# VectorE's order within a pass: masked Gram behind the residual, state update ahead of the routing's totals

### What is the reference?

```python
def step(W, inp):
    xt, vt = inp
    y = xt @ W.T
    err = y - vt
    gW = scale * (err.T @ xt)
    return (W - eta * gW, y)
...
top_p, top_i = jax.lax.top_k(probs, TOP_K)
top_p = top_p / (jnp.sum(top_p, axis=-1, keepdims=True) + EPS)
...
for e in range(E):
    out = out + x @ expert_w[e] * gate[:, e:e + 1]
out = (out / acc[:, None]).reshape(B, S, H)
...
xn = _layernorm(x, axis=-1)
s = _L0_attn_ref(xn, L0_attn_W0, L0_attn_Wkv, L0_attn_bkv, L0_attn_eta)
g = _silu(_L0_ffn_ref(xn, L0_ffn_router_w, L0_ffn_router_b, L0_ffn_expert_w))
x = x + s * g
```

### What does the change do?

In a pass, the second factor, the fourth factor and the residual come ahead of the masked Gram, which came first; and in passes with routing the state's update comes directly behind the reciprocal of the denominator, and no longer behind the reciprocal of the total.

```diff
             for k in range(1, LAST_ITER):
...
-                if chunk(k + SQUARE):
-                    masked_gram(k + SQUARE)
                 if chunk(k - 1 + SQUARE):
                     second_factor(k - 1 + SQUARE)
                 if chunk(k - 1 + PROD4):
                     fourth_factor(k - 1 + PROD4)
                 residual(k)
+                if chunk(k + SQUARE):
+                    masked_gram(k + SQUARE)
                 for g in group_after(k, MARKED):
                     mark(g)
...
                 for g in routed:
                     one_over_denominator(g)
+                if routed:
+                    update(k)
                 for j in fresh:
                     mean_and_variance(j)
...
                 for g in routed:
                     one_over_total(g)
-                if routed:
-                    update(k)
                 for g in routed:
                     gate_factor(g)
```

### Where does the old version spend its time?

One profiled execution on the slowest core, in us unless ns is written; L12 is line 12 of the kernel. 1 busy time (PEld: TensorE's weight loads), 2 busy tenths in 40 slices (PEclk: granted clock), 3 DMA queues, 4 the chain that ended last, 5 costly groups with the idle time before them and its releaser, 6 DMA issues.

```text
span 297.0 us, 9640 instructions; the slowest of 8 cores (292.3 to 297.0 us)
## 1 busy us (share of the span) xinstructions
PE 267.3 (90%) x2800; PEld 255.6 (86%) x2800; DVE 252.6 (85%) x1174; ACT 183.9 (62%) x682; POOL 208.0 (70%) x478
## 2 busy tenths in 40 slices
PE   6389999999999999999999999999999898999920
PEld 6378999999999999989999899989998898999820
DVE  0798566889999989998999989998989998888995
ACT  1325567666767676667777676767666676665420
POOL 3045362486868876798769785997679987877683
PEclk9685799999999999999999999999999999999995
DMA  3899700000000000000000000000000000000000
GB/s 90 245 302 319 264 2 3 1 2 3 1 11 3 11 2 11 2 10 4 1 12 2 10 3 12 1 11 3 10 3 11 2 2 11 12 7 7 8 1 18
DMA packets 4658, 10.67 MB, mean 36 GB/s; under 512 B 1664, under 2 KB 3328, under 8 KB 3712
## 3 DMA queue, kind: packets, MB, share of 16 engines
q1 hardware_dynamic: 4176, 9.44, 10.3%
q10 hardware_dynamic: 432, 0.63, 0.8%
HBM read 9.02 MB, written 1.05 MB: 34 GB/s over the span
## 4 chain that ended last, share of the span: by engine, by line
PE 55%; DVE 31%; issue 6%; POOL 3%; DMA 2%; ACT 1%; DVEq 0%; POOLq 0%
PE e_bank L1227 17%; PE chain_bank L1193 10%; DVE prod L855 5%; PE chain_bank L1207 4%; PE t_bank L1112 3%; DVE total L915 3%; PE factor_bank L1170 3%; DVE acc L921 3%; PE power_bank L1156 3%; PE factor_bank L1164 3%; DMA x_all<-x_rows 2%; PE power_bank L1145 2%; DVE state_vr L844 2%; PE chain_bank L1201 2%; DVE stats L781 2%
## 5 line engine op out<-in xcount | busy, mean ns | idle before, releaser
L1227 PE MATMUL e_bank<-w_hi,xt_lo 128*128 128x256 f16 x256 | 68.6, 274 | 0.0
L408 POOL TENSOR_TENSOR pair<-prod 128x256 f32<-128x256 f32 x62 | 46.8, 755 | 27.1 <-DVE prod L855 27.1
L1227 PE MATMUL e_bank<-w_lo,xt_hi 128*128 128x256 f16 x256 | 65.1, 273 | 0.0
L1227 PE MATMUL e_bank<-w_hi,xt_hi 128*128 128x256 f16 x256 | 64.8, 276 | 0.0
L376 POOL TENSOR_TENSOR xt_lo<-xt,xt_hi 128x256 f16<-128x256 f32 x64 | 42.8, 669 | 26.2 <-ACT xt L574 24.1
L568 ACT ACTIVATE xt_hi<-t_bank 128x256 f16<-128x256 f32 x64 | 24.5, 383 | 46.5 <-PE t_bank L1112 46.5
L1193 PE MATMUL chain_bank<-state_vr,xt 128*128 128x80 f32 x256 | 44.9, 272 | 6.6 <-DVE state_vr L844 5.5
L1193 PEld LDWEIGHTS chain_bank<-state_vr,xt 128*128 128x128 f32 x256 | 38.8, 195 | 11.0 <-DVE state_vr L844 10.6
L855 DVE TENSOR_TENSOR prod<-z_raw,gate 128x512 f32<-128x512 f32 x62 | 43.3, 700 | 0.1
L555 ACT ACTIVATE xs<-x_all,shift,root 128x256 f32<-128x256 f32 x64 | 37.9, 596 | 2.0 <-DVE shift L740 1.5
L562 ACT ACTIVATE z_raw<-e_bank 128x512 f32<-128x512 f32 x64 | 37.6, 588 | 0.6 <-PE e_bank L1227 0.5
(11 more groups left out here) (117 smaller groups left out, 850.0 us busy)
## 6 DMA issues: line engine op xcount, KB each, us to landing
x_all<-x_rows SPq DMA_DIRECT2D x7, 1024.0 KB, 16.6
x_all<-x_rows SPq DMA_DIRECT2D x1, 768.0 KB, 4.5
out_rows<-z_sum SPq DMA_DIRECT2D x12, 64.0 KB, 1.7
w_raw<-experts ACTq DMA_DIRECT2D x1, 512.0 KB, 7.7
x_all<-x_rows SPq DMA_DIRECT2D x1, 256.0 KB, 7.1
out_rows<-z_sum SPq DMA_DIRECT2D x8, 32.0 KB, 1.5
state_raw<-state_t ACTq DMA_DIRECT2D x1, 80.0 KB, 7.1
bias_eta<-bias ACTq DMA_DIRECT2D x1, 24.5 KB, 4.6
```

Of the source, the lines that this page charges most:

```text
L408: nc.gpsimd.tensor_tensor(pair[:, j % 3].rearrange("p e c -> p (e c)"), prod[:, j % 3, 0:half].rearrange("p e c -> p (e c)"), prod[:, j % ...
L1227: ins = nc.tensor.matmul(bank[:, own, :], x, w[:, own, :], start=(piece == 0), stop=(piece == PIECES - 1), skip_group_check=True)
```

### What were the times without the change?

| what | value |
|---|---|
| median of 3 runs | 299.69 us (299.6 to 300.38) |
| the profiled execution, its own time | 298.83 us |
| its span, slowest core (all cores 292.3 to 297.0) | 297.0 us |
| TensorE matmul busy | 267.3 us, 90% |
| VectorE busy | 252.6 us, 85% |
| GpSimd busy | 208.0 us, 70% |
| ScalarE busy | 183.9 us, 62% |
| chain that ended last: TensorE, VectorE | 55%, 31% of the span |
| L844 state update, idle before it | 8.5 us, for L1207 of TensorE |
| L1193 weight loads, idle before them, for L844 | 10.6 us |

### What did the forecast say?

The prediction took TensorE as nearly always busy, released once a pass by VectorE. Routing counted nothing; 2.4 us for first guesses, perhaps a little for the square, less some earlier-state gain, made 1.8 us: 301.5 us, range 298.6 to 303.2.

### What happened to the run time?

The edit cost 0.61% of the run time.

The changed kernel takes 300.75 us (median of 20 runs, 299.6 to 301.62), the kernel before 298.99 us (median of 20 runs). The ratio is 1.0061, with a 95% interval of 1.0044 to 1.0077: slower by 0.6%, or 1.8 us. One run of the kernel before, at 312.98 us, was a disturbed one, as were a few in the experiments (in one of 314.7 us two cores showed a granted TensorE clock of 0.87 and 0.88, where the others had 0.92 to 0.98), and such runs are left out of the ratios.

What follows compares the result with a forecast made beforehand.

Steps and rivals of the forecast that it cites:

- The state comes about 0.6 us earlier in passes with routing, and nothing is gained.: Passes computing routing totals: state about 0.6 us earlier, but TensorE then waits at the third factor's product; nothing counted gained.
- Between two second factors VectorE loses one masked Gram and gains another, so its time stays.: VectorE around passes computing routing totals: one masked Gram leaves, another enters between two second factors; no change in time.
- The delay of the masked Gram's square: All passes: a later masked Gram may cost its square a little too; no separate size given.
- Seven passes with first guesses lose 0.34 us each, 2.4 us.: Seven passes computing the normalization's first guesses: masked Gram between residual and update delays the state's product, 0.34 us each, 2.4 us.
- The small operations run shorter in their new place, and 20 passes give back 0.2 us each: Totals' passes: second factor really earlier, 0.2 us in each of 20; less 2.4 us, ends at 298.1 us; chance faster 0.21.
- The 0.6 us that the prediction took off for the earlier state: Places where the earlier state helps: some unsized gain set against the 2.4 us loss, leaving 1.8 us in all.

### Why was the prediction right?

It said 301.5 us, 1.8 us above a time of before of 299.7, with a range of 298.6 to 303.2; the kernel took 300.75 us against 298.99 in the same runs, 1.8 us more. The direction and the sum were right; of the sum's terms one was twice too large, and one that was counted as nothing was not nothing. That the size came out to the tenth is luck.

**The main cause** is the masked Gram's place in the passes that compute routing totals. With the whole change, but with the masked Gram put back first in those passes, the kernel took 294.45 us against 300.75: this place costs 6.3 us. The rest of the change gives back 4.5 us of them, against 298.99 us before, and 1.8 us of loss are left. By parts of the change: the kernel with the masked Gram's move alone took 303.59 us (ratio to the kernel before 1.0183, interval 1.0136 to 1.0231), that with the update's move alone 297.74 us (ratio 0.9976, interval 0.9952 to 1.0001).

**"The state comes about 0.6 us earlier in passes with routing, and nothing is gained."** Right for what it describes. In one such pass, of a kind that six of the ten are, the update went from 3.72 to 3.27 us behind the state's product, 0.45 us earlier, and ten of these passes shrank from 41.46 to 37.79 us. The wait moved to the third factor's product, as was said: its matmuls now idle 10.7 us for the second factor, 1.0 us before. With the update's move alone the ten passes and the ten behind them took 81.73 us, against 81.65 before: nothing gained.

**"Between two second factors VectorE loses one masked Gram and gains another, so its time stays."** This step failed in part: by VectorE's own work it stays, but in that kind of pass of the changed kernel the second factor came 4.93 us after the state's product instead of 4.74. GpSimd's first factor waits for the masked Gram. With that late, it starts 1.41 instead of 0.48 us after the state's product and takes 0.74 instead of 0.29 us, so GpSimd's later operations run later. VectorE's denominator of 128x4 elements ends with GpSimd's running one, and took 0.69 us instead of 0.43. The six passes of this kind, with the ones behind them, became 1.3 us longer (48.49 to 49.79 us); in the other four, where GpSimd's first factor had run late before too, the denominator took 0.16 us in both kernels and the pairs 33.17 us. From pass 49 on, where every second pass has routing, 0.8 us more were lost. With three larger operations of GpSimd cut to 8 columns in these passes, which leaves most of their results out, the denominator took 0.17 us and the changed kernel 289.78 us, though neither VectorE nor TensorE had idled for a result of GpSimd in the main loop. What the exchange hid is that its two halves are of different worth: in the pass with routing a masked Gram in front fills a gap and is nearly free, in the pass behind it it holds up the second factor by 0.33 us. The change gives up the first to gain the second; with both, the kernel takes the 294.45 us. The delay of the masked Gram's square, which the prediction counted a little for, does not show: TensorE's weight loads for it idled 1.2 us for the masked Gram, 0.8 us before.

**"Seven passes with first guesses lose 0.34 us each, 2.4 us."** The mechanism is right, the term twice too large. Six of them lose 0.20 us each, 1.23 us in the traces; with the masked Gram put back first in these six alone they took 25.00 us in sum instead of 26.21, and the kernel 299.8 us (ratio 1.0038 instead of 1.0061, with overlapping intervals). The 0.34 us is what VectorE's own work would add, and VectorE had 0.09 us to spare within such a pass: from its gating product to the third factor 0.69 us passed before, now 0.60. The rest is GpSimd again. The negated mean in this chain ends with a GpSimd operation both times, at 155.32 with the quarter sum at 155.29 before, at 156.26 with the quarter sum at 156.23 after. That sum moved by only 0.20 us against the state's product, as GpSimd's queue had idle time ahead of it that took up the rest. The seventh pass, the first of the loop, hangs on the start of the kernel: it took 4.61 us before and 4.19 after, but 4.60 to 5.14 in the four other kernels in which GpSimd does all its work, and 3.84 to 5.09 on the cores of the kernel before alone, so nothing can be said of it.

**"The small operations run shorter in their new place, and 20 passes give back 0.2 us each"**, the strongest way to a faster kernel, did not come in sum. In the pair measured the total did run shorter (0.30 instead of 0.38 us), but the denominator ran longer; only in two of the ten pairs, from passes 25 and 41, did the second factor come earlier, by 0.29 us. In one form the gain exists all the same. With the masked Gram first in the routing passes only, the second factor of that pair came at 4.35 us, 0.39 us earlier than before the change.

So the term for the guesses was 1.2 us too large, and the one for routing left out 1.3 us in ten pairs and 0.8 us from pass 49 on. The 0.6 us that the prediction took off for the earlier state has its like in passes 5 and 6 (7.50 us instead of 8.01), and the start of the kernel was 0.6 us shorter in this trace, on which the prediction said nothing. The errors cancelled.

### What carries over to other kernels?

An instruction moved to where its own engine has room also moves what another engine starts from it, and if the two engines lock each other out, small operations on the first then end when the second one's large operations do (here 0.69 instead of 0.43 us for one of 128x4 elements): read both timelines side by side before counting a move as neutral. Look for where one order is good and the other bad, pass by pass: the same instruction in front was free in one kind of pass (it filled a wait) and cost 0.33 us in the next, so an order for each kind of pass gained 1.4% where one new order for all of them lost 0.6%. And a state that arrives earlier is worth nothing when a later product of the same pass then waits for something that did not move.

### What did the runs show of the hardware?

A VectorE operation on 128x4 elements takes 0.17 us with GpSimd free of large work and 0.43 or 0.69 us when it meets one, and then ends within 0.03 us of it (the denominator of the routing, in different passes and kernels). It goes the other way too: GpSimd's select of 128x128 takes 0.29 us beside VectorE's small operations and 0.74 us beside the gating product of 0.68 us, and its product of 128x64 goes from 0.32 to 0.69 us when it is the one beside it. How much of a large kernel can hang on GpSimd's time was not expected: with three GpSimd operations cut from 1.84 us (0.72, 0.67 and 0.45) to 0.59 us in 17 passes, the changed kernel took 289.78 instead of 300.75 us, while neither VectorE nor TensorE had idled for a result of GpSimd in the main loop. The profile does not count such a hold as a wait: it stands in the duration of the held operation, as busy time.
